# Conv, attention and expert mix on one core: correlations ahead of the logits, the -1/2 power on GpSimd in place of ScalarE's square root, and pooled tokens as products in two column halves

### What is the reference?

```python
x = x + conv(gn(x))            # group norm over 32 groups
    # conv: t2 = 1x3 conv of x; t3 = 7 shifted correlations of channel a with channel b over all pixels;
    #       t10 = the weighted t3, applied to 7 row shifts of t2; t7 = 1x5 depthwise of t2;
    #       t8 = 5x5 dilated depthwise of x; result t8 - (t10 - t7)
t = to_tokens(x)               # 3136 tokens of 64
n = (t - mean(t)) / sqrt(var(t) + 1e-5)
t = t + linear_attention(n)    # elu + 1 features, cos and sin weights, denominators, dense
n = (t - mean(t)) / sqrt(var(t) + 1e-5)
logits = n @ gate_w.T + gate_b; probs = softmax(logits over tokens)
vals, idx = top_k(probs, 8) for each expert
pooled[e] = sum over its 8 tokens of n * vals
out[e] = gelu([pooled, 1] @ weight1[e]) , then [.., 1] @ weight2[e]
t = t + scatter_add(idx, out[e] * vals)
```

### Which lines change?

The pixel transposes and correlations of the next pair move ahead of the u2 transposes and logits of this one. Both norms take (variance + eps) to the power -1/2 on GpSimd, where ScalarE took the square root and VectorE the reciprocal; some tiles at which parts of a norm are done move with it. Pooled tokens are computed with the routing weights as the stationary operand and 128 columns of tokens moving, even tiles into partitions 0 to 63 and odd tiles into 64 to 127; a second product adds the halves and turns them. The back stage is put in a new order on PE, DVE and ACT, and PE waits for areas D and E alone before the K stage.

```diff
-SUM_TILES = [None, None, 0, 4]
-STD_TILE = 8
-SCALE_TILES = [None, None, 9, 10]
-SPLIT_TILES = [None, None, 11, 12]
-UTS_TILES = [None, 2, 13, 15]
+SUM_TILES = [None, None, 1, 5]
+STD_TILES = [None, None, 6, 10]
+SCALE_TILES = [None, None, 8, 12]
+SPLIT_TILES = [None, 0, 9, 13]
+UTS_TILES = [None, 2, 12, 18]
...
-STATS_TILE, MEAN_TILE, CENTRE_TILE, VAR_TILE, NORM_TILE = 3, 12, 13, 15, 16
+STATS_TILE, MEAN_TILE, CENTRE_TILE, VAR_TILE, SPREAD_TILE, NORM_TILE = 3, 13, 13, 15, 16, 18
...
+            uses = [("t3t", "C"), (("conv", 0), "A"), (("conv", 1), "B"), (("yt", 0), "C"), (("conv", 2), "A"),
+                    (("yt", 1), "B")]
+            uses += [(("wt", 0), "C"), (("wt", 1), "B"), ("pool", "E")] if routing else []
+            uses += [(("conv", 3), "C")] + ([("pool_turned", "E")] if routing else [])
+            return uses + [(("uts", 0, 0), "D"), (("uts", 1, 0), "E")]
...
+            def deviations(sums, std, pair, g, turn):
+
+                pool.wait_ge(*sums.at(pair, g + 1))
+                passed(pool)
+                pool.tensor_scalar(ST[:, g % 2, 2, :], ST[:, g % 2, 1, :], 1.0 / C, LN_EPS, ALU.mult, ALU.add)\
+                    .then_inc(variance.sem, 1)
+                pool.wait_ge(*turn)
+                pool.tensor_tensor(out=ST[:, g % 2, 3, :], in0=ST[:, g % 2, 2, :], op=ALU.pow,
+                                   in1=NEGH[:, 0:1].broadcast_to([P, 2 * GROUP])).then_inc(std.sem, 1)
+
+            def group_norm(here):
+
+                pool.wait_ge(*here.emptied("gvar"))
+                pool.tensor_tensor(out=MV[:, 7:8], in0=MV[:, 6:7], in1=NEGH[:, 0:1], op=ALU.pow)\
+                    .then_inc(gn_scale.sem, 1)
...
+                    if k in STD_TILES:
+                        deviations(ln1_sums, ln1_std, pair, STD_TILES.index(k), variance.at(pair, STD_TILES.index(k) - 1))
+                    if here.span == "loop" and k == SPREAD_TILE:
+                        group_norm(here)
...
-                for j in range(SLOTS + POOL_LAG):
+                for j in range(ALL_SLOTS):
                     if slot_of_step(j, RECIP_LAG + 1):
                         split((j - RECIP_LAG - 1) // 4)
                     if here.span == "loop" and POOL_LAG <= j < POOL_LAG + POOL_PIECES:
                         tap_sum(j - POOL_LAG)
-
+                    if j - 5 in LN2_SLOTS:
+                        deviations(ln2_sums, ln2_std, pair, LN2_SLOTS[j - 5], variance.at(pair, 3 + LN2_SLOTS[j - 5]))
+                deviations(ln2_sums, ln2_std, pair, NG - 1, variance.at(pair, 2 + NG))
+                for g in range(2) if here.span == "loop" else ():
+                    deviations(ln1_sums, ln1_std, pair + 1, g, variance.at(pair, 3 + NG + g))
...
-            def group_norm(here):
-
-                act.wait_ge(*here.filled("gvar"))
-                act.activation(MV[:, 6:7], here.area("gvar")[:, 0:1], ACT.Sqrt, bias=EPS[:, 0:1])\
-                    .then_inc(*here.empty("gvar"))
...
-            def deviations(sums, std, pair, g):
-                act.wait_ge(*sums.at(pair, g + 1))
-                act.activation(ST[:, g % 2, 2, :], ST[:, g % 2, 1, :], ACT.Sqrt, scale=1.0 / C,
-                               bias=EPS[:, 0:1])\
-                    .then_inc(std.sem, 1)
...
                 if routing:
                     shares(here)
+                for g in range(2):
+                    tokens(here, 1, g)
+                if routing:
                     routing_weights(here)
                 for g in range(2):
-                    tokens(here, 1, g)
-                    if g == 1:
+                    high_part(pair, g)
+                    if g == 0:
                         split_tokens(here, 0)
...
+                if here.span == "loop":
+                    columns(here)
...
+            link(dve.tensor_tensor(out=BOTH[:, :], in0=IDN[:, 0:C], in1=IDN[:, C:P], op=ALU.add))
...
-                link(dve.reciprocal(st[:, 3], st[:, 2]))
...
+            def pool_sums(here):
+
+                dve.wait_ge(*here.filled("pool"))
+                dve.tensor_copy(OS[:, 1, 0:P], here.area("pool")[:, 0:P]).then_inc(*here.empty("pool"))
...
             def back(here, pair, before):
+
+                if before is None:
+                    depthwise(here, pair, 51)
+                    taps(here)
+                    depthwise(here, pair, FIRST_PIECES)
+                else:
+                    depthwise(here, pair, PIECES)
+                    taps(here)
+                    dve.wait_ge(*t_stored.at(before, 1))
+                    routing(here)
+                conv_residual(here, pair, 0)
                 if before is not None:
-                    routing(here)
-                    depthwise(here, pair, 7)
                     shares(here)
+                conv_residual(here, pair, 1)
+                norm_sums(here, 1, ln1_sums, 0)
+                norm_sums(here, 1, ln1_sums, 1)
+                norm1_scale(pair, 0)
                 if before is not None:
-                    depthwise(here, pair, PIECES)
-                else:
-                    depthwise(here, pair, 51)
-                taps(here)
-                if before is None:
-                    depthwise(here, pair, PIECES)
+                    pool_sums(here)
+                low_part(pair, 0)
+                norm1_scale(pair, 1)
                 if before is not None:
-                    dve.wait_ge(*t_stored.at(before, 1))
                     pooled(here)
-                for g in range(NG):
-                    conv_residual(here, pair, g)
-                    if g in (1, 2):
-                        norm_sums(here, 1, ln1_sums, g - 1)
-                        norm1_scale(pair, g - 1)
-                        low_part(pair, g - 1)
+                conv_residual(here, pair, 2)
+                conv_residual(here, pair, 3)
...
-                    if j - 6 in LN2_SLOTS:
-                        norm_scale(2, ln2_std, pair, LN2_SLOTS[j - 6]).then_inc(un2_ready.sem, 1)
+                    if j - 7 in LN2_SLOTS:
+                        norm_scale(2, ln2_std, pair, LN2_SLOTS[j - 7]).then_inc(un2_ready.sem, 1)
...
+                passed(pe)
                 for t in range(TILES):
-                    r = tile_rows(t)
-                    ins = pe.matmul(here.area("pool")[:, 0:C], UT[2][0:r, t, :], WT[0:r, t, :],
-                                    start=t == 0, stop=t == TILES - 1)
+                    r, half = tile_rows(t), HALVES[t % 2]
+                    ins = pe.matmul(here.area("pool")[half, 0:P], WT[0:r, t, :], UT[2][0:r, t, :],
+                                    start=t < 2, stop=t >= TILES - 2)
                 ins.then_inc(*here.fill("pool"))
 
+            def pool_turned(here):
+
+                pe.wait_ge(*here.emptied("pool"))
+                pe.wait_ge(*here.room("pool_turned"))
+                passed(pe)
+                for i in range(2):
+                    half, experts = HALVES[i], slice(i * EXPERTS, (i + 1) * EXPERTS)
+                    ins = pe.matmul(here.area("pool_turned")[0:C, experts], OS[:, 1, half],
+                                    BOTH[:, experts], start=True, stop=True)
+                ins.then_inc(*here.fill("pool_turned"))
+
             def back(here, pair, routing):
-                correlations(here)
+
+                turned_correlations(here)
+                conv(here, 0)
+                conv(here, 1)
+                for g in (0, 1):
+                    pe.wait_ge(*here.emptied(("conv", g)))
+                    passed(pe)
+                    to_tokens(here, 1, g)
+                    if g == 0:
+                        conv(here, 2)
                 if routing:
                     routing_weights(here)
-                turned_correlations(here)
+                    pool_tokens(here)
+                conv(here, 3)
                 if routing:
-                    pool_tokens(here)
-                for g in range(NG):
-                    conv(here, g)
-                    if g in (1, 2):
-                        for w in here.all_emptied([("conv", m) for m in range(g)]):
-                            pe.wait_ge(*w)
-                        passed(pe)
-                        to_tokens(here, 1, g - 1)
-                    if g == 2:
-                        split_tokens(here, pair, 0)
+                    pool_turned(here)
+                split_tokens(here, pair, 0)
...
-                for w in here.all_before():
+                for w in here.all_before("DE"):
...
+                if here.span == "loop":
+                    correlations(here)
```

More of the change, by code:

```diff
@@ L189, in program @@
         GWT = sb("GWT", [P, C])
+        BOTH = sb("BOTH", [P, C])
         UA = sb("UA", [P, 3, 2, C])
@@ L200, in program @@
         GBC = sb("GBC", [C, 1])
-        EPS = sb("EPS", [P, 1])
         NEG1 = sb("NEG1", [P, 1])
+        NEGH = sb("NEGH", [P, 1])
         BS = sb("BS", [P, NPIX, 6])
@@ L221, in front_uses, with correlation_uses @@
```

(107 more changed lines are left out.)

### What did one profiled run look like?

How to read it: one execution, slowest core, us unless ns; L and a number is a source line. 1 busy time by engine, 2 the same in 40 slices (tenths; PEclk the granted TensorE clock), 3 DMA queues, 4 the chain that set the end, 5 groups by cost and what they waited for, 6 DMA issues and landing times.

```text
span 4077.2 us, 52073 instructions
## 1 busy us (share of the span) xinstructions
PE 3586.0 (88%) x17556; PEld 1798.3 (44%) x17556; DVE 2994.3 (73%) x3523; ACT 1687.9 (41%) x1798; POOL 1248.6 (31%) x1327
## 2 busy tenths in 40 slices
PE   4798998989889998989889899899989898899976
PEld 2344444444544444444444445344444444544453
DVE  6878876788677876788767886778767887548823
ACT  0145533455254534445434553445435554343310
POOL 1015620176013740156201760127501572011100
PEclk8899998999999998999989999999989999899967
DMA  1000000000000001000000000000010000100045
GB/s 47 17 1 1 1 17 25 1 1 1 25 17 1 1 1 41 1 1 1 17 25 1 1 1 25 17 1 1 1 41 1 1 1 16 30 1 1 1 116 200
DMA packets 18676, 70.96 MB, mean 17 GB/s; under 512 B 8781, under 2 KB 13421, under 8 KB 13485
## 3 DMA queue, kind: packets, MB, share of 16 engines
q1 hardware_dynamic: 18365, 67.10, 5.3%
HBM read 37.26 MB, written 29.84 MB: 16 GB/s over the span
## 4 chain that ended last, share of the span: by engine, by line
issue 48%; PE 33%; DVE 8%; POOL 7%; ACT 2%; DMA 1%; SPq 1%; POOLq 0%; DVEq 0%; ACTq 0%
PE ps_D L1499 11%; POOL UA L549 4%; PE ps_E L1463 4%; PE ps_C L1488 3%; PE ps_A L1446 3%; PE ps_B L1446 3%; DVE RR L1106 2%; PE ps_E L1474 1%; DVE region L1076 1%; DVE arena L911 1%; PE ps_C L1417 1%; POOL RS L581 1%; PE ps_E L1512 1%; POOL RR L574 1%; DVE region L1085 1%
## 5 line engine op out<-in xcount | busy, mean ns | idle before, releaser
L562 POOL TENSOR_TENSOR arena<-arena,UHL 128x896 f32<-128x896 f32 x350 | 764.6, 2210 | 226.3 <-ACT UHL L695 211.6
L1499 PE MATMUL ps_D<-region,small 128*128 128x448 f32 x1792 | 785.2, 562 | 32.9 <-DVE OS L1112 32.8
L549 POOL TENSOR_TENSOR UA<-region,CS 128x128 f32<-128x128 f32 (+1 forms) x400 | 178.8, 449 | 1837.8 <-DVE region L986 795.3
L1085 DVE TENSOR_TENSOR region<-region,ps_C 128x896 f32<-128x896 f32 x448 | 485.9, 1085 | 247.9 <-PE ps_C L1488 247.9
L1499 PEld LDWEIGHTS ps_D<-region,small 128*128 128x128 f32 x1792 | 321.2, 194 | 346.7 <-issue 284.8
L734 ACT ACTIVATE EQ<-ps_B,NEG 128x896 f32<-128x896 f32 x224 | 225.6, 1007 | 480.4 <-PE ps_B L1446 480.3
L911 DVE SCALAR_TENSOR_TENSOR arena<-arena,W8C 128x896 f32<-128x896 f32 (+1 forms) x418 | 416.8, 1010 | 1.2
L1417 PE MATMUL ps_C<-region,UA 128*128 128x512 f32 (+1 forms) x800 | 382.7, 601 | 2.9 <-ACT region L627 2.9
L734 ACT ACTIVATE EQ<-ps_A,NEG 128x896 f32<-128x896 f32 x224 | 225.6, 1007 | 350.8 <-PE ps_A L1446 350.7
L695 ACT ACTIVATE UHL<-arena,W8C 128x896 f32<-128x896 f32 x350 | 361.2, 1032 | 0.0
L1052 DVE SCALAR_TENSOR_TENSOR region<-region,ps_B 128x1024 f32<-128x1024 f32 (+1 forms) x200 | 243.9, 1219 | 159.8 <-ACT region L713 156.4
(11 more groups left out here) (310 smaller groups left out, 5772.9 us busy)
## 6 DMA issues: line engine op xcount, KB each, us to landing
arena<-x SPq DMA_DIRECT2D x8, 1568.0 KB, 6.6
t_keep<-Y SPq DMA_DIRECT2D x7, 1568.0 KB, 6.8
w_keep<-region SPq DMA_DIRECT2D x7, 784.0 KB, 5.7
CST<-t_keep SPq DMA_DIRECT2D x2, 1568.0 KB, 10.0
small<-t_keep SPq DMA_DIRECT2D x2, 1568.0 KB, 12.8
plane<-w_keep SPq DMA_DIRECT2D x4, 784.0 KB, 15.9
UHL<-t_keep SPq DMA_DIRECT2D x2, 1568.0 KB, 12.3
out<-CST SPq DMA_DIRECT2D x2, 1568.0 KB, 11.7
```

The source lines that it names most:

```text
L562: pool.tensor_tensor(out=X[:, cut], in0=X[:, cut], in1=PRODUCT[m % 3], op=ALU.add).then_inc(pool_taps.sem, 1)
L1085: dve.tensor_tensor(out=q, in0=q, op=ALU.mult, in1=here.area(key)[:, :].rearrange("p (c n) -> p c n", c=2)[:, :, 0:PIX])\
L1499: ins = pe.matmul(here.area(key)[:, 0:PIX], MW[i][:, c, :], Q[s % 3][:, c, :], start=c == 0, stop=c == NCHUNK - 1)
```

### How long did it take before?

| | before |
|---|---|
| median of 3 runs | 4075.51 us (4073.82 to 4081.14) |
| the profiled execution's own time | 4079.0 us |
| its span in the trace | 4077.2 us |
| TensorE (PE) busy | 3586.0 us, 88% |
| VectorE (DVE) busy | 2994.3 us, 73% |
| ScalarE (ACT) busy | 1687.9 us, 41% |
| GpSimd (POOL) busy | 1248.6 us, 31% |
| mean granted TensorE clock | 0.94 |

### Did it help?

Change in run time: -3.9%.

The changed kernel takes 3917.78 us (median; 3914.82 to 3919.51) against 4074.66 us for the kernel before: ratio 0.9614, 95% interval 0.9597 to 0.9631. That is 157 us less. The profiled spans are 3917.6 us and 4077.2 us.

What follows compares the result with a forecast made beforehand. TensorE was taken to set the pace where the change acts, with back-stage waits for VectorE in series with its work. Savings of 98 + 56 + 15 = 169 us gave 3906 us, between 3845 and 3970 us.

Steps and rivals of the forecast that it cites:

- Q-stage term of 56 us: Q stages: ScalarE's square-root table swaps hold up the exponential, VectorE, then TensorE; sixteen at 3.5 us give 56 us.
- K-stage term of 15 us: K stages: absent table swap and later token splits give about 2 us a pair, 15 us.
- The back stage, 98 us forecast: Seven back stages: filled TensorE waits and a shorter pooled product save 14 us each, 98 us.
- about 12 us of waits filled per back stage: Back stage: correlations first and convolution over routing fill about 12 of TensorE's 17 us of waits.
- The pooled product, 2 us forecast: Back stage: two column halves halve the 5.93 us product, less 1 us for turning, saving 2 us.
- The rival, power exposed on GpSimd: 64 layer-norm groups behind GpSimd's tap sums, each exposed 4 us: 256 us back, 4162 us; little weight, slower 0.05.

### Why was the prediction right, and where it was not?

**The main cause.** The back stage between two pairs was rearranged so that TensorE has work of its own during both chains that run on other engines: the pixel transposes and correlations (19 us) stand while the last second-norm group is normalised, and the first convolutions stand while VectorE and ScalarE do the routing. The seven back stages fell from 593.7 to 486.5 us, 107.2 of the 160 us between the two profiled executions. It takes both halves. With the correlations moved ahead and the old order kept, the kernel took 4218.99 us against 4081.45 us, because a 16.79 us routing wait opened, and its back stages took 739.7 us; with the new order and the correlations left behind the logits it took 3991.84 us, 74 us more than the changed kernel, with back stages of 567.4 us.

**The outcome, right.** 3906 us was forecast (3845 to 3970) and 3917.78 us measured; faster was right. That 169 us forecast and 157 us measured lie so close is partly luck: a Q-stage term of 56 us had nothing behind it, and a K-stage term of 15 us was 35 us too small.

**The back stage, 98 us forecast, 107.2 us measured.** Right in direction and size, less so in its parts. The prediction had about 12 us of waits filled per back stage and 2 us of work saved. TensorE's waits fell by 6.6 us on average (19.5 to 12.8 us), and its busy time by 8.7 us (65.3 to 56.7 us). So the waits were over-sized by nearly two times, and a gain that the sum did not have made up for it. The shorter pooled product is 3.6 us of the busy time. Most of the rest is the clock, as the other products are the same: the granted mean of the seven back stages went from 0.88 to 0.955, since the logits and the last convolution no longer follow a long wait. A wait on TensorE was paid twice here, once as idle time and once at the lower of its two levels, 1.2 instead of 2.4 GHz: after a 6.60 us wait two products took about 1.5 us, later 0.75 us.

**The pooled product, 2 us forecast.** In the four of seven back stages in which it ran at full clock it went from 5.93 us to 3.20 us, and the turning product of 0.39 us stands later, in time that was a wait anyhow. Right there. In the other three it took 9.5 to 9.8 us before and 4.8 to 4.9 us after, so the mean fell from 7.5 to 3.9 us; the prediction had read one of the faster ones.

**The table swaps in the Q stage, 56 us forecast, nothing measured.** This is the step that failed. The prediction took a 3.73 us wait of TensorE in a Q slot for the effect of a table swap that stood beside it, and counted sixteen of them. Each Q stage but the last has one such wait, seven in all, and they are 3.72 to 3.73 us before and 3.79 to 3.80 us after. The eight Q stages took 1917.0 us before and 1920.6 us after. Around that wait, before:

```profile
922.55 7.01 POOL L562 TENSOR_TENSOR arena<-arena,UHL 128x896 f32<-128x896 f32 x3 [0.34 <-POOL RS L581]
922.90 2.68 DVE L911 SCALAR_TENSOR_TENSOR arena<-arena,W8C 128x896 f32<-128x896 f32 x1
...
924.08 1.28 ACT L632 ACT_TABLE_LOAD   x1
...
925.70 1.28 ACT L734 ACT_TABLE_LOAD   x1
```

and after:

```profile
892.95 4.97 POOL L586 TENSOR_TENSOR arena<-arena,UHL 128x896 f32<-128x896 f32 x2 [0.34 <-POOL RS L605]
893.29 2.68 DVE L934 SCALAR_TENSOR_TENSOR arena<-arena,W8C 128x896 f32<-128x896 f32 x1
...
897.02 1.72 PE L1513 MATMUL ps_E<-region,small 128*32 128x448 f32 x8 [3.80 <-DVE region L1108]
...
898.30 2.60 POOL L550 TENSOR_TENSOR ST<-ST,NEGH 128x14 f32<-128x14 f32 x1
```

The swap is gone and the wait is 3.80 us. What holds TensorE is VectorE's queue: a depthwise piece that takes 2.68 us here, and 1.0 us as a mean of all, stands ahead of the query features. In either kernel's trace seven such pieces of 128x896, one in each of these Q stages, lie wholly inside two tap sums of GpSimd that follow one another; in the changed kernel they took 2.68 to 2.70 us, and 301 that touch no tap sum took 1.15 us (median). Each of the seven ended 0.95 us after the tap sum in which it had begun, so it looks held until that one was done, and the second tap sum took 2.93 to 2.95 us where the first took 2.07 to 2.08 us. The Trainium skill, "GPSIMD Engine Reference", Key points, says that GpSimd shares its SBUF interfaces with VectorE and that instructions with two SBUF inputs contend; these pieces read two, and the trace agrees. ScalarE had done its exponential at 923.1 us in the kernel before, TensorE began the input of the next one at 930.6 us, and that one ran at 931.5 us, after 4.53 us of idle time. So ScalarE swapped tables in time that it had to spare. The wait's releaser, VectorE's feature product, had pointed there all along. With the square root put back on ScalarE in the changed kernel, its last one behind the copies of pixel columns, it took 3922.46 us, ratio to before 0.9619 against 0.9614: 111 table loads or 2 in the whole run, no difference that can be told. With the power alone put into the kernel before, which takes the swaps away too, the Q stages took 1918.1 us. The Trainium skill, "ScalarE: Activation LUTs", What ACT_TABLE_LOAD costs, puts a switch at 1283 ns plus about 1380 ns of draining. The trace of the kernel before has the 1283 ns; the draining is not seen in it, as the 39 loads at the square root's line had 0.7 us of idle time before them in all, and here the measurement decides.

**The K stage, 15 us forecast, 50.3 us measured.** Under-sized by three times. The swaps were a small part; the larger one is where token splits and group-norm products stand among the key tiles. Before, PSUM area D went to the group mean just ahead of the splits, TensorE waited 1.57 us and 1.50 us and then did its next tile at half rate. With these places alone moved in the kernel before, the K stages fell by 36 us and the kernel took 4028.39 us against 4076.02 us, ratio 0.988. With the power alone put into the kernel before they fell by 13 us.

**The rival, power exposed on GpSimd.** It was named with 4 us for each of 64 groups. The power takes 2.58 us, and in the old order it is exposed three times per back stage: with the power alone the kernel took 4116.21 us against 4081.45 us, slower by 0.8%. In the new order the last second-norm group waits 3.10 us for it on VectorE while TensorE is in the correlations. So the rival's mechanism is real, at about a seventh of its price, and the other half of the change hides it.

**What stays open.** How much of the 74 us for the correlations' place is owed to the longer power alone was not tried; it would take the new order with square roots and late correlations. No run takes the parts of the new order apart (the convolution over the routing, the order of residuals and norms, the wait for areas D and E alone) or has the pooled product in its new form alone. That the tap sum is what stretches the depthwise piece to 2.68 us rests on the trace; no run took it away.

### What carries over to other kernels?

Before you shorten a chain on other engines, list what TensorE can do on its own and place it where that chain runs; a piece of free work moved from one wait to another only moves the wait, so fill both ends in the same change (here the correlations' move alone was 3.4% slower, the whole change 3.9% faster). Read a wait by its releaser, and ask what stood in that engine's queue; a table load beside a wait is a cause only if the engine had input waiting. When something waits in order on an engine, put the independent copies that feed TensorE ahead of it: with the square roots on ScalarE in the new order, moving the last one behind the copies of pixel columns took the kernel from 3974.32 to 3922.46 us, one line and 52 us.

### What did the runs show of the hardware?

A power on GpSimd took 2578 to 2604 ns for 128x14 elements in all 64 cases, eight times ScalarE's root of the same shape, beside 208 ns for a scale and add on the same engine. A wait of TensorE of 6.60 us was followed by about 6 us at half rate, and one of 3.82 us by a set of eight transposes at 1.97 us instead of 1.04 us; two waits of 1.57 us and 1.50 us, with 0.94 us of work between them, were followed by 4 us at half rate as well, while after a wait of 1.29 us the correlations took the 13.60 us that they took before. The depthwise pieces of 128x896 that VectorE began during a tap sum of GpSimd and that lay wholly inside two of them took 2.68 us instead of 1.15 us.
